# Value matmuls issued in pairs of quads, with four probability buffers

### What is the reference?

```python
def _self_attention(q, k, v, mask):
    scale = 1.0 / math.sqrt(q.shape[-1])
    scores = jnp.einsum('bthd,bshd->bhts', q, k * scale) + mask
    attn = jax.nn.softmax(scores, axis=-1)
    return jnp.einsum('bhts,bshd->bthd', attn, v)
...
context = _self_attention(q, k, v, mask)
for _ in range(REPETITIONS - 1):
    context = _self_attention(context, k, v, mask)
```

### What does the change do?

In ORDER the 12 V units of a step, which stood apart, stand in six adjacent pairs; the first of each pair moves back to the second's place, or near it. The A and B units keep their number and nearly their mutual order. The probability buffers become four instead of three, and the context array cx moves behind them in the shared work array.

```diff
+PROBS = 4
 ORDER = """
-    A A
-    B B A A B B V
-    B A A B max1 V A B B A copy1
-    B ctx0 A B A V ctx1
-    B A A B V hi A
-    B B V B A A rest B V copy0 A A
-    B B A mid V A B A B A
-    B A low parts0 B A B qt0 B
-    B A A V B A A A B qt1 B A
-    B A B V A B A max0 B A
-    B V B B A A A B
-    B B A V A
-    B V B parts1
+    A A B B A A B B B A A B max1 V V A
+    B B A copy1 B ctx0 A B A ctx1 B A A B V V
+    hi A B B B A A rest B V V copy0 A A B B
+    A mid A B A B A B A low parts0 B A B qt0 B
+    B A A V V B A A A B qt1 B A B A B
+    A B A max0 B A B V V B B A A A B B
+    B A A B V V B parts1
 """
...
-        prob = work[:, 0:6144].rearrange("p (s c) -> p s c", s=3)
-        cx = work[:, 6144:10240].rearrange("p (k c) -> p k c", k=NT)
+        prob = work[:, 0:2048 * PROBS].rearrange("p (s c) -> p s c", s=PROBS)
+        cx = work[:, 8192:12288].rearrange("p (k c) -> p k c", k=NT)
...
-                if ci == 0 and not (isinstance(s.n, int) and NQ * s.n + qd < 3):
-                    act.wait_ge(prob_used, NQ * s.n + qd - 2)
+                if ci == 0 and not (isinstance(s.n, int) and NQ * s.n + qd < PROBS):
+                    act.wait_ge(prob_used, NQ * s.n + qd - PROBS + 1)
...
-                                     prob[:, qd % 3, a * pitch:a * pitch + w], start=(j == 0), stop=(j == 4 * T + 3))
+                                     prob[:, qd % PROBS, a * pitch:a * pitch + w], start=(j == 0), stop=(j == 4 * T + 3))
```

More of the change, by code:

```diff
@@ L552, in step @@
                         wait_alone(pool, exp_done, NC * s.n + CHUNKS_TO[qd + 1], pool_tally)
-                        v = prob[:, qd % 3, 0:HG * pitch].rearrange("p (h c) -> p h c", c=pitch)[:, :, 0:P]
+                        v = prob[:, qd % PROBS, 0:HG * pitch].rearrange("p (h c) -> p h c", c=pitch)[:, :, 0:P]
                         pool.affine_select(out=v, in_=v, compare_op=ALU.is_ge, fill=0.0, base=0,
@@ L654, in exps @@
                 first = chunks[ci][0] * pitch
-                dst = prob[:, qd % 3, first:first + n * pitch].rearrange("p (h c) -> p h c", c=pitch)[:, :, 0:w]
+                dst = prob[:, qd % PROBS, first:first + n * pitch].rearrange("p (h c) -> p h c", c=pitch)[:, :, 0:w]
                 act.activation(dst, src, ACT.Exp).then_inc(exp_done, 1)
```

### What does the profiler show before the change?

The page is one execution under the profiler, slowest core; times in us unless marked ns, Lnnn a source line. Parts: engine busy times, 40 slices in busy tenths (PEclk is TensorE's granted clock), DMA queues, the critical chain, the costliest instruction groups (busy, mean ns, idle before and its releaser), DMA issues.

```text
span 951.7 us, 17444 instructions
## 1 busy us (share of the span) xinstructions
PE 870.7 (91%) x6146; PEld 414.0 (44%) x6146; DVE 723.9 (76%) x1335; ACT 564.1 (59%) x1152; POOL 248.9 (26%) x460
## 2 busy tenths in 40 slices
PE   2986858999999999999999999999999999999878
PEld 2743646843433443334343343333443344433347
DVE  2288303688889988898889988899888898888436
ACT  2263410156677767677677766776766666766641
POOL 7223200013222332223322332223332122221210
PEclk9898988999999999999999999999999999999989
DMA  8285899154467544765457654576436654460002
GB/s 272 97 260 150 206 206 233 46 72 65 75 94 107 70 75 72 107 101 65 75 81 107 90 73 75 84 108 74 80 73 90 102 77 71 71 88 13 5 20 88
DMA packets 54334, 93.23 MB, mean 98 GB/s; under 512 B 13269, under 2 KB 39145, under 8 KB 51945
## 3 DMA queue, kind: packets, MB, share of 16 engines
q1 hardware_dynamic: 47592, 73.26, 45.9%
q0 software_dynamic: 4032, 14.68, 5.7%
q10 hardware_dynamic: 2624, 4.19, 1.3%
HBM read 70.53 MB, written 18.87 MB: 94 GB/s over the span
## 4 chain that ended last, share of the span: by engine, by line
PE 65%; DVE 18%; ACT 7%; DMA 4%; issue 4%; SPq 1%; POOL 0%; ACTq 0%; DVEq 0%; POOLq 0%
PE ps L1026 20%; PE ps L1011 16%; PE ps L995 15%; DVE mx L788 11%; PE ps L935 5%; ACT work L656 5%; DMA work<-in_L_ffn_w 3%; PE ps L998 3%; PE ps L1058 3%; DVE qT L828 2%; DVE cT L803 1%; DVE qst L736 1%; ACT qst L608 1%; DVE hn L713 1%; PE ps L920 1%
## 5 line engine op out<-in xcount | busy, mean ns | idle before, releaser
L788 DVE TENSOR_REDUCE mx<-ps 128x1 f32<-128x512 f32 (+3 forms) x912 | 547.4, 652 | 108.0 <-PE ps L998 58.3
L656 ACT ACTIVATE work<-ps 128x512 f32<-128x512 f32 (+1 forms) x960 | 477.7, 556 | 222.2 <-PE ps L1011 219.1
L995 PE MATMUL ps<-kst,qst 96*128 96x512 bf16 (+3 forms) x1152 | 325.2, 328 | 6.2 <-DVE mx L788 3.3
L1011 PE MATMUL ps<-qst,kst 99*128 99x512 bf16 (+3 forms) x1152 | 306.2, 327 | 2.1 <-ACT work L656 0.9
L1026 PE MATMUL ps<-work,vst 128*32 128x512 f32 (+3 forms) x2304 | 245.5, 498 | 13.5 <-ACT work L656 11.1
L554 POOL TENSOR_SCALAR_AFFINE_SELECT work<-work 128x512 f32<-128x512 f32 x192 | 126.0, 656 | 430.4 <-ACT work L656 430.4
L995 PEld LDWEIGHTS ps<-kst,qst 96*128 96x128 bf16 x1152 | 111.9, 98 | 146.9 <-DVE mx L788 88.3
L1011 PEld LDWEIGHTS ps<-qst,kst 99*128 99x128 bf16 x1152 | 99.1, 97 | 165.2 <-ACT work L656 97.5
L998 PE MATMUL ps<-mask_r,mask_l 128*128 128x128 bf16 x768 | 148.5, 220 | 0.0
L1026 PEld LDWEIGHTS ps<-work,vst 128*32 128x32 f32 x2304 | 46.0, 107 | 96.8 <-ACT work L656 46.3
L998 PEld LDWEIGHTS ps<-mask_r,mask_l 128*128 128x128 bf16 x768 | 75.6, 98 | 17.1 <-issue 0.3
(11 more groups left out here) (88 smaller groups left out, 461.3 us busy)
## 6 DMA issues: line engine op xcount, KB each, us to landing
qst<-q_parts SPq DMA_DIRECT2D x144, 128.0 KB, 6.8
kst<-k_parts SPq DMA_DIRECT2D x144, 128.0 KB, 7.5
work<-in_L_ffn_w POOLq DMA_DIRECT2D x12, 1024.0 KB, 12.2
vst<-v_ones SPq DMA_DIRECT2D x24, 512.0 KB, 10.8
q_parts<-qT SPq DMA_DIRECT2D x64, 96.0 KB, 2.0
work<-in_L_ffn_w ACTq DMA_DIRECT2D x4, 1024.0 KB, 10.5
v_ones<-vt SPq DMA_DIRECT2D x16, 256.0 KB, 3.7
q_parts<-qst SPq DMA_DIRECT2D x16, 192.0 KB, 2.8
```

The lines of the kernel that those rows point to most:

```text
L656: act.activation(dst, src, ACT.Exp).then_inc(exp_done, 1)
L788: dve.tensor_reduce(mx[:, heads[0]:heads[-1] + 1, i, half], src, AX.X, ALU.max).then_inc(nat_used, 1)
L995: last = pe.matmul(o, qst[0:KS, s.u, q0:q0 + P], kst[0:KS, s.u, S * a + k0:S * a + k0 + w], start=True, stop=not diag)
L1011: last = pe.matmul(ps[:, ST_BANK + s.bank(NC, ch), x_h * w:(x_h + 1) * w], kst[0:KM, s.u, S * a + P * j:S * a + P * (j + 1)], qst[0:KM, s. ...
```

### How fast was the old version?

| | |
|---|---|
| time, median of 3 | 951.08 us (950.86 to 951.11) |
| profiled execution: time, span | 953.49 us, 951.7 us |
| busy over the span: PE, PEld, DVE, ACT, POOL | 91%, 44%, 76%, 59%, 26% |
| chain that ended last: PE, DVE, ACT, DMA | 65%, 18%, 7%, 4% |
| row maxima on DVE (L788), mean of 912 | 652 ns |
| exponentials on ACT (L656), mean of 960 | 556 ns |
| V matmuls (L1026), 2304 records, eight to a unit | 245.5 us busy |
| start to start of 512-wide bf16 scores on PE (517.38 to 517.60) | 0.22 us |

### What happened to the run time?

New time over old: 1.0079, so slower.

The changed kernel takes 958.57 us (median of 4, 956.78 to 958.9); the kernel before takes 950.97 us (median of 4). The ratio is 1.0079, with a 95% interval of 1.0062 to 1.0097: slower, where 937 us was forecast. The span of the profiled execution went from 951.7 to 956.7 us.

The account below looks back on a forecast made before the run. PE time was worth most, down to DVE's floor of 24.6 us a step. Of 40 us on PE (29 from pairs, 11 from waits), a third to a half, 14 us, should arrive: 937 us, 923 to 951 in 8 of 10.

Parts of the forecast that it names:

- A pair saves 0.2 us of PE time, 29 us in all: On PE, the second V's weights load while the first runs: 0.2 us x 6 pairs x 24 steps = 29 us.
- The wait of 0.5 us before the first V of a half should go: One V a step waits about 0.5 us for the accumulator copy, 11 us in all; issued later, most should go.
- DVE's time stays, and a third to a half of PE's gain arrives: DVE's 24.6 us a step stay; of 40 us gained on PE, 0.6 us a step, 14 us, reach the kernel.
- Four wide pairs each starve DVE for 0.4 us, 961 us: Rival: four wide pairs a step cost 1.6 us less a 1.2 us gain, 961 us; slower by over 0.2%: chance 0.15.
- DVE is busy 24.6 of the 27.8 us of a step: In the steady steps DVE is busy 589.6 of 668 us, taken as 24.6 us of 27.8 us for each of 24 steps.
- A fourth buffer covers the later release: With a fourth probability buffer, no exponential needs a quad whose V stands behind it; no size given.

### Why was the prediction wrong?

The forecast was 937 us; the kernel took 958.57 us. The main cause of the slowdown is that two of the six moves took a V unit (the f32 value matmuls of one quad) out of a stretch in which PE, without it, mostly waits for DVE (1.22 us a step, and 0.45 us in a step of the first two rounds), and put it where DVE waits for PE. The two are V0 and V6, the first and the seventh V of a step, one step being one of the 24 passes of the attention. With these two V units back in their places, and the other four pairs and the four buffers kept, the kernel took 943.2 us instead of 958.6, against 951.4 us for the kernel before in the same session.

- "A pair saves 0.2 us of PE time, 29 us in all": right for one pair on PE; what failed is what becomes of it, in the next two points. A pair of 512-wide units takes 1.86 us instead of two times 1.00 us, and spares one lead-in of 0.09 us. The Trainium skill, in "TensorEngine Tiling (Array Packing)", Key Properties, says that a change of tiling mode drains TensorE; the fixed 0.15 us inside a V and the 0.09 us before it agree with that, but each turn here also goes between bf16 and f32, and no run parts the two. Nor does a run show that the loading of the second V's weights under the first is what saves the time, as the prediction supposed.
- "The wait of 0.5 us before the first V of a half should go": this step failed. The wait was for the copy of the accumulator, as supposed, but it was only the first part of a block by DVE, which copies the accumulator out and divides for about 1.2 us before it takes the next row maxima. V0 ran through most of this block. Moved two B units later, it left the block empty: PE got one B and one A unit further, then the next A unit (scores whose row maxima DVE takes) waited 1.22 us for a bank, and V0's time came on top. In all PE waited 34.1 us for DVE in the steady stretch, against 14.4 us of waits before. Putting V0 back alone shortened a step from 30.58 to 30.10 us and the kernel to 948.3 us.
- "DVE's time stays, and a third to a half of PE's gain arrives", which could only be as idle time that DVE loses: this step failed too. DVE's busy time did stay (723.9 and 724.3 us), but its waits listed in a step rose, from 3.03 to 3.40 us. DVE waits for PE in certain places only. What counts is PE time in those, and there the pair of V6 and V7 (the seventh and eighth V) takes 0.86 us more than V7 alone did (1.86 in place of 1.00 us). PE was hardly earlier for the move: for want of V6 it ran one A and one B unit, then waited 0.45 us for DVE, and reached the pair 18.46 us after the copy-out that begins the step, where it had reached V7 at 18.75 us. DVE's wait behind the pair grew from 1.06 to 1.60 us. Putting V6 back alone restored 1.06 us and took the kernel to 953.5 us; forming this pair alone in the order of before raised it to 1.60 us and took the kernel to 954.8 us.
- "Four wide pairs each starve DVE for 0.4 us, 961 us", the rival that was held less likely: it named the right mechanism for one of the two losses, but not where, and missed the other, so that its time came near is luck. Only one wide pair added such a wait, 0.54 us. The other wide pairs stand where DVE has work in its banks, or where the singles starved it as much: the pair of V8 and V9 brings one wait of 0.97 us where the singles brought 0.32 and 0.67 us.
- "DVE is busy 24.6 of the 27.8 us of a step": the steady 668 us hold about 22 steps, not 24; a step is 30.17 us and DVE's busy time in it 26.6 us (589.6 / 668 of it). Both were set too low by the same factor; DVE's idle share, 12%, was right.
- "A fourth buffer covers the later release": no run formed pairs with three buffers, so the need for it is not shown; that it costs nothing is. With four buffers and the order of before the kernel took 951.3 us, ratio 1.0005 (0.9980 to 1.0030).

The sums close: in the first two rounds the move of V6 costs 0.40 us a step and that of V0 0.48 us, in the last round V6's move gains 0.19 us and V0's costs 0.40 us. Over the 16 and 6 steps that the steady stretch holds, this is 5.3 us for V6 and 10.1 us for V0. The traces bear it out over the whole attention: from the first copy-out to the last it took 711.6 us before and 718.9 us changed, 713.5 us with V6 put back, 708.5 us with V0 put back and 703.2 us with both. The medians agree, less closely: the kernels with one of them put back were 5.1 and 10.3 us faster than the changed one, or 6.1 and 10.6 us by their ratios to the kernel before.

### What carries over to other kernels?

When two engines take turns at setting the pace within a step, a unit of the one is free where it waits for the other and costs its whole length elsewhere; so a reordering is priced place by place, by what waits at the old place and at the new one. A wait that stands before an instruction need not go when the instruction moves: here the next unit that needed the busy engine waited instead, and longer, and the work that had filled the gap was paid again elsewhere. Merging neighbours is worth having where it needs no such move: four of the six pairs made this kernel 0.8% faster than it was.

### What did the runs show of the hardware beyond what was expected?

The same edit had the opposite sign in different rounds of one kernel: pairing the seventh and eighth V of a step, and no others, lengthened a step by 0.36 us where DVE also had the next query to transpose, and shortened it by 0.21 us where it had not. Also, a turn from bf16 scores to f32 values and back had the same price whatever the width: pairs of 512 and 512, 512 and 384, and 256 and 128 columns took 1.86, 1.64 and 0.79 us against 2.00, 1.79 and 0.93 us for the same units apart, 0.14 to 0.15 us less, and each spared one lead-in of 0.09 us.
